# Adding the attention score mask on VectorE instead of on TensorE

## What was changed

The product that lays the mask into the bank is gone, and each score product starts its own block. VectorE adds the mask to the bank in place, with one 128x512 instruction a group (`msk`), just ahead of the group's maxima, which wait for it. The bf16 identity and its copy on VectorE are gone. The order of all other units, and of the banks, stays.

```diff
@@ -61,12 +61,12 @@
 """)
 
 DVE_ORDER = units("""
-    stats:1 wplus:0 identb:0 stats:2 xn:1 cen:0 xn:2 fve:0 ft:0 stats:0 xn:0 tab:0 tab:2 krot:2 xTe:0 krot:1 tab:1
+    stats:1 wplus:0 stats:2 xn:1 cen:0 xn:2 fve:0 ft:0 stats:0 xn:0 tab:0 tab:2 krot:2 xTe:0 krot:1 tab:1
     kcos:1 qrot:0 qrot:4 kadd:1 qcos:4 agg:0 qcos:0 qadd:4 qadd:0 cen:1 kcos:2 fve:1 kadd:2 ft:1 qrot:1 ve:0 qcos:1
     krot:0 qadd:1 kcos:0 kadd:0 zz:0 qrot:6 qcos:6 qTe:1 qadd:6 qmul:6 qrot:3 gbias:1 qcos:3 qadd:3 qmul:3 th:0
-    cen:2 gbias:2 fve:2 qrot:5 qrot:2 qcos:5 ft:2 kTe:0 qadd:5 qcos:2 mx:6 qadd:2 qrot:7 mx:3 zz:1 qTe:5 qcos:7 mx:4
-    rinv:6 qTe:2 mx:1 qadd:7 mx:5 pTe:6 rinv:4 norm:4 mx:2 th:1 rinv:5 cTe:6 cen:3 pTe:4 rinv:2 fve:3 norm:2 pTe:5
-    ft:3 rinv:1 mx:0 pTe:2 rinv:3 mx:7 cTe:4 rinv:0 norm:0 cTe:2 zz:2 rinv:7 norm:7 pTe:3 pTe:1 th:2 cen:4 fve:4
+    cen:2 gbias:2 fve:2 qrot:5 qrot:2 qcos:5 ft:2 kTe:0 qadd:5 qcos:2 msk:6 mx:6 qadd:2 qrot:7 msk:3 mx:3 zz:1 qTe:5 qcos:7 msk:4 mx:4
+    rinv:6 qTe:2 msk:1 mx:1 qadd:7 msk:5 mx:5 pTe:6 rinv:4 norm:4 msk:2 mx:2 th:1 rinv:5 cTe:6 cen:3 pTe:4 rinv:2 fve:3 norm:2 pTe:5
+    ft:3 rinv:1 msk:0 mx:0 pTe:2 rinv:3 msk:7 mx:7 cTe:4 rinv:0 norm:0 cTe:2 zz:2 rinv:7 norm:7 pTe:3 pTe:1 th:2 cen:4 fve:4
     ft:4 zz:3 pTe:0 th:3 thB:0 hb:0 gu:1 gu:2 gy:2 gst:2 gst:1 gz:2 gz:1 gg:2 so:2 gg:1 so:1 fin:1
 """)
 
@@ -161,7 +161,6 @@
 
 
         identf = sb("identf", [128, 128])
-        identb = sb("identb", [128, 128], BF16)
         maskt = sb("maskt", [128, TILES, 2, 128], BF16)
         rope_s = sb("rope_s", [128, 2, 1 + TILES, DH])
         qk_w = sb("qk_w", [128, 2, DH])
@@ -480,19 +479,15 @@
                 after_copy(eng, "qTe", s)
                 after_copy(eng, "kTe", n)
                 after_copy(eng, "kTe", n - 1)
-                after_dve(eng, "identb", 0)
-                eng.wait_ge(l_mask, 16)
                 bank_free(eng, "S", s)
                 bank = bank_of("S", s)
                 keys = kTb[:, j, 128 * (n - 1):128 * (n - 1) + 192].rearrange("p (a c) -> p a c", c=64)
                 windows = [keys[:, 0:2][:, ::-1, :], keys[:, 1:3]]
-                nc.tensor.matmul(bank[:, :].rearrange("p (u b c) -> p u b c", u=2, b=2), identb[:, :],
-                                 maskt[:, n - 1].unsqueeze(2).to_broadcast([128, 2, 2, 128]), start=True, stop=False)
                 for u in range(2):
                     for b in range(2):
                         c = 2 * u + b
                         last = nc.tensor.matmul(bank[:, 128 * c:128 * c + 128].rearrange("p (a c) -> p a c", a=2),
-                                                qT[:, s, 128 * c:128 * c + 128], windows[u], start=False, stop=(c == 3))
+                                                qT[:, s, 128 * c:128 * c + 128], windows[u], start=True, stop=True)
                 last.then_inc(pe["S"], 1)
 
             def turn_p(s):
@@ -879,8 +874,15 @@
                 nc.vector.tensor_tensor(total[rows_], bank_of(of, i)[rows_, :], swapped[rows_],
                                         ALU.add).then_inc(dv[kind], 1)
 
+            def masked(s):
+                after_pe(eng, "S", s)
+                eng.wait_ge(l_mask, 16)
+                four = bank_of("S", s)[:, :].rearrange("p (u b c) -> p u b c", u=2, b=2)
+                nc.vector.tensor_tensor(four, four, maskt[:, tile_of(s) - 1].unsqueeze(2).to_broadcast([128, 2, 2, 128]),
+                                        ALU.add).then_inc(dv["msk"], 1)
+
             def maxima(s):
-                after_pe(eng, "S", s)
+                after_dve(eng, "msk", s)
                 nc.vector.tensor_reduce(nb[:, s, :], bank_of("S", s)[:, :].rearrange("p (c n) -> p c n", c=4), AX.X,
                                         ALU.max, negate=True).then_inc(dv["mx"], 1)
 
@@ -949,9 +951,6 @@
                     nc.vector.tensor_tensor(res[:, i - 1], so[:, i - 1], xt[:, i], ALU.add).then_inc(dv["fin"], 1)
                 if kind == "wplus":
                     weights_plus_one()
-                if kind == "identb":
-                    eng.wait_ge(l_ident, 16)
-                    nc.vector.tensor_copy(identb[:, :], identf[:, :]).then_inc(dv["identb"], 1)
                 if kind == "stats":
                     stats(i)
                 if kind == "xn":
@@ -980,6 +979,8 @@
                 if kind == "qadd":
                     b = slot(T_SLOTS, i)
                     rotated("qadd", i, "Q", tile_of(i), "qcos", t1[:, b], t2[:, b])
+                if kind == "msk":
+                    masked(i)
                 if kind == "mx":
                     maxima(i)
                 if kind == "rinv":
```

## The computation

```python
xn = layernorm(x)                       # (2, 1024, 256)
q, k, v = xn @ Wq.T, xn @ Wk.T, xn @ Wv.T   # 16 query heads, 4 key heads, head size 128
q, k = rope(rms_norm(q)), rope(rms_norm(k))
q = q * 128 ** -0.5
scores = q . k                           # 4 query heads share a key head
mask = (dist >= 0) & (dist <= 64)        # dist = query position - key position
att = softmax(where(mask, scores, float32_min))
s = (att @ v) @ Wo.T
# beside it: a small network on the last token of a batch ("net"): 4 steps of
# thought += gelu(layer_norm(thought) @ d1 + b1) @ d2 + b2, broadcast through a gate
g = silu(layer_norm(xn + sigmoid(xn @ gate_w + gate_b) * (thought @ bc_w + bc_b)))
out = x + s * g
```

## Where the time went without the edit

| | before |
|---|---|
| time, median of 3 runs | 98.31 us (98.22 to 109.89) |
| the profiled execution: its own time | 99.01 us |
| its span on the slowest core (core 6) | 97.2 us (cores 94.5 to 97.2) |
| TensorE (PE) matmul busy | 87.1 us, 90% |
| VectorE (DVE) busy | 61.1 us, 63% |
| ScalarE (ACT) busy | 48.1 us, 49% |
| GpSimd (POOL) busy | 36.6 us, 38% |
| mask products (L489) | 8, the first at 49.2 us, the last at 64.7 us |
| chain that ended last | PE 77%, DMA 7%, POOL 5%, DVE 2% |

### Its profile

One profiled execution on the slowest core, in us unless ns is written; L12 is line 12 of the kernel. 1 busy time (PEld: TensorE's weight loads), 2 busy tenths in 40 slices (PEclk: granted clock), 3 DMA queues, 4 the chain that ended last, 5 costly groups with the idle time before them and its releaser, 6 DMA issues.

```text
span 97.2 us, 1626 instructions; the slowest of 8 cores (94.5 to 97.2 us)
## 1 busy us (share of the span) xinstructions
PE 87.1 (90%) x496; PEld 57.7 (59%) x496; DVE 61.1 (63%) x151; ACT 48.1 (49%) x193; POOL 36.6 (38%) x62
## 2 busy tenths in 40 slices
PE   1832999999998799999999999999999999999960
PEld 1202444344642445455978979996868776878840
DVE  0440561058999999973899996999653203219780
ACT  0520140575225659836857999999944034120110
POOL 2330230455966958844725160465000200003630
PEclk9999999999999999999999999999999999999998
DMA  2879999999999810000000000000000000000003
GB/s 62 187 180 346 300 271 337 386 224 319 291 343 324 250 56 0 0 0 0 0 0 10 0 0 0 0 0 3 7 0 0 0 0 7 0 0 0 0 3 108
DMA packets 4061, 9.76 MB, mean 100 GB/s; under 512 B 594, under 2 KB 1811, under 8 KB 3796
## 3 DMA queue, kind: packets, MB, share of 16 engines
q1 hardware_dynamic: 3760, 9.57, 32.3%
q10 hardware_dynamic: 292, 0.08, 0.5%
HBM read 8.99 MB, written 0.26 MB: 95 GB/s over the span
## 4 chain that ended last, share of the span: by engine, by line
PE 77%; DMA 7%; POOL 5%; DVE 2%; issue 2%; ACTq 1%; ACT 1%; POOLq 0%; DVEq 0%
PE bank L393 15%; PE bank L530 15%; PE bank L519 8%; PE bank L494 7%; DMA colv<-cols 7%; PE bank L414 6%; PE net L568 4%; PE net L578 4%; PE bank L474 4%; PE bank L502 4%; PE bank L489 2%; POOL t L759 2%; PE bank L445 2%; PE net L585 2%; PE bank L463 1%
## 5 line engine op out<-in xcount | busy, mean ns | idle before, releaser
L651 ACT ACTIVATE junk<-bank 128x128 bf16<-128x128 f32 (+1 forms) x44 | 11.5, 276 | 11.7 <-PE bank L393 6.7
L393 PE MATMUL bank<-Wq,xT 128*128 128x512 f32 x32 | 15.4, 604 | 0.0
L530 PE MATMUL bank<-Wo,cT 128*128 128x256 f32 x64 | 14.9, 383 | 0.0
L530 PEld LDWEIGHTS bank<-Wo,cT 128*128 128x128 f32 x64 | 11.8, 190 | 2.2 <-ACT cT L659 0.8
L667 ACT ACTIVATE prob<-bank,nb 128x128 f32<-128x128 f32 x32 | 11.3, 421 | 0.0
L651 ACT ACTIVATION_READ_ACCUMULATOR junk<-bank 128x1 f32 (+1 forms) x44 | 9.1, 206 | 0.0
L779 POOL TENSOR_TENSOR frs<-fve,neghalf 128x1 f32<-128x1 f32 x5 | 3.2, 630 | 15.3 <-DVE fve L907 15.3
L494 PEld LDWEIGHTS bank<-kTb,qT 128*128 128x128 f32 x64 | 8.4, 192 | 0.2
L494 PE MATMUL bank<-kTb,qT 128*128 128x128 f32 x64 | 8.4, 275 | 0.0
L393 PEld LDWEIGHTS bank<-Wq,xT 128*128 128x128 f32 x32 | 5.5, 190 | 4.9 <-issue 4.7
L732 POOL TENSOR_TENSOR rq<-sse,neghalf 128x4 f32<-128x4 f32 x8 | 8.1, 1015 | 0.6
(11 more groups left out here) (115 smaller groups left out, 167.0 us busy)
## 6 DMA issues: line engine op xcount, KB each, us to landing
Wq<-wq SPq DMA_DIRECT2D x4, 512.0 KB, 11.1
Wo<-wo SPq DMA_DIRECT2D x4, 512.0 KB, 20.2
d_s<-d1w SPq DMA_DIRECT2D x1, 1024.0 KB, 12.1
d_s<-d2w SPq DMA_DIRECT2D x1, 1024.0 KB, 18.1
Wk<-wk SPq DMA_DIRECT2D x2, 256.0 KB, 5.7
Wv<-wv SPq DMA_DIRECT2D x1, 512.0 KB, 8.3
Vb<-Va SPq DMA_DIRECT2D x3, 128.0 KB, 10.0
xt<-x SPq DMA_DIRECT2D x2, 128.0 KB, 2.4
```

Source lines behind the costliest of these rows:

```text
L393: last = nc.tensor.matmul(dst, xT[:, n, c, :], w[:, c, :], start=(c == 0), stop=(c == DC - 1))
L530: last = nc.tensor.matmul(projected(n), cT[:, slot(CT_SLOTS, s), 128 * h:128 * h + 128], Wo[:, G * j + h, :], start=(s == first_of(n) and ...
L651: last = nc.scalar.activation(junk[rows_, at % 2, 128 * h:128 * h + 128], bank_of(of, i)[rows_, 128 * h:128 * h + 128], ACT.Square, accum_ ...
```

## Forecast, written ahead of the run

Both TensorE and VectorE were taken as full where the change acts, with VectorE binding after it: adds of 5.8 us, less 0.8 idle and 0.8 slack, about 4.2 us late; 98.3 + 4.2 = 102.5 us, range 100.8 to 104.0.

## On the chip

Slower: a run takes 4.3% more time than it did.

| | before | after |
|---|---|---|
| time, median | 98.37 us (4 runs, 98.22 to 109.89) | 102.69 us (4 runs, 102.16 to 103.7) |
| ratio of the means, without the runs of 109.89 and 103.7 us | | 1.0427, 95% interval 1.0374 to 1.0481 |
| the profiled execution: its own time, its span | 99.01 us, 97.2 us (core 6) | 102.16 us, 100.4 us (core 0) |
| VectorE busy | 61.1 us | 66.2 us |
| chain that ended last | PE 77%, DVE 2% | PE 49%, DVE 25% |

The change costs 4.3 us.

A forecast was written before the change was run, and what follows sets the result against it.

The forecast's parts named there:

- The place: From 50 to 70 us VectorE is full, with one 0.81 us idle stretch; with the adds, TensorE waits for VectorE there.
- The price of one add: Each 128x512 add on VectorE costs 0.69 us plus a little for the maxima's wait, 0.72 us; eight make 5.8 us.
- The reserve: VectorE has 0.8 us idle to spare, so it runs about 5.0 us late after the last maxima.
- about 4.2 us late: TensorE's first output projection starts this late: VectorE's 5.0 us less 0.8 us slack behind the context copy.
- The end: Behind the first output projection TensorE is full in a fixed order, so the whole 4.2 us delay reaches the end.
- TensorE's 2 us: The eight mask products' time, about 2 us, doesn't help, as TensorE waits for VectorE in this stretch and idles instead.
- the good case: Rival: VectorE's lateness is absorbed, TensorE stays the bound, 2 us return, 96.4 us; chances: over 2% faster 0.03, within 2% 0.05.

## Looking back

### Why the prediction was right, and what in it was not

The main cause, shown: between the first maxima and the first output projection VectorE had only about 1.2 us to give, and the eight adds of 128x512 take 5.8 us there (0.73 us each from the start of an add to the start of its maxima, 0.70 and 0.71 for the last two). They moved the last maxima by 4.58 us and the first output projection by 3.94 us; that delay went through to the end, 4.36 us at VectorE's last instruction, and the kernel took 102.69 us in place of 98.37. With the same eight adds run where nobody waited for their sums, and the mask left to TensorE, the kernel still took 3.2 us more than the kernel before beside it (2.93 us at VectorE's last instruction), so it is the engine's time and not a longer dependence inside each group. With the product put back beside the adds, the first output projection came 22.83 us after the first product for a score bank in place of 22.84: what TensorE was spared had become idle time.

Point by point:

- **The place.** The prediction said that VectorE is full from 50 to 70 us and that TensorE would come to wait for it. The trace of the changed kernel shows five such waits of TensorE in that stretch, the last of 0.44 us for the context copy that the prediction named, where the kernel before shows none.
- **The price of one add.** 0.72 us was charged, 0.69 for the instruction and a little for the wait; 0.73 us was measured for six of the eight. The Trainium skill, "VectorE: DVE Perf Modes", gives in its section on the TRN2 errata (N + 151) / 0.96 ns for a 32-bit add of N elements, 691 ns for 512; this add, with a bf16 table as one operand and in place in PSUM, took 690 ns in the median. The same page, in "The DRAIN you can't avoid", found a semaphore after each of eight copies to cost nothing extra. Here the wait did cost: 0.73 us to the maxima that wait for the add, 0.59 us to those that don't, and 1.09 us over eight at the last maxima; the measurement decides.
- **The reserve.** One idle stretch of 0.8 us was counted. The adds' 5.8 us moved the last maxima by 4.6 and not 5.0, so about 1.2 us of idle time was taken back ahead of them. The slack of 0.8 us between the context copy and the first output projection gave 0.64. The term "about 4.2 us late" was therefore 3.94. With the adds in the first four groups only, and the product in the others, the first output projection came 1.76 us late, with the idle time used up and the slack untouched.
- **The end.** The prediction let the whole delay and nothing more reach the end. That step missed: 0.09 us came on up to the broadcast product, and 0.37 us between that product and the addition on VectorE behind it. The second part is no effect of the adds. The change also dropped one small copy early in VectorE's stream and the buffer it writes; with both back and all else as changed, the 0.37 us were gone. This and the overstated 4.2 us nearly cancel, which is luck, and why 102.5 us looks closer than its terms are.
- **TensorE's 2 us.** The prediction said that the 2 us of the products don't help, which held. But it read the chain of waits as saying that TensorE was a bound beside VectorE, and priced the good case at 96.4 us on that (98.3 less 2 is 96.3). With the mask left out altogether, neither product nor add, the kernel was only 0.38 us faster than the kernel before (0.34 us by the trace). That good case never existed: TensorE's products could go for almost nothing, as ScalarE and VectorE, shown busy 14.93 and 13.84 us of the 15 from 50 to 65 us, already set the pace; which of them did where isn't shown. The Trainium skill, "Trainium Kernel Development and Optimization", section "Performance Expectations", calls matmul busy time a bad metric for how close a kernel is to roofline, the limit of the hardware, because matmuls are pipelined. The traces agree that it misleads: TensorE shows 4.00 us busy of 4.00 in a stretch from which its mask products could be taken for almost nothing.

What stays open: what holds the addition behind the broadcast up by 0.37 us. Two loads on the DMA queues for instructions lie near that moment in the changed kernel, but both are shown only after the addition has started (at 89.4 and 89.7 us on core 4, the addition at 89.08), so nothing shows them holding it up; and one of them also lies there with the copy back. Nor was it taken apart whether the dropped copy or its dropped buffer matters, or whether ScalarE or VectorE set the pace before the change. Nor was it tried to move VectorE's other work out of the stretch with the adds kept.

### What to carry to other kernels

Price a move of work between two full engines by the engine that receives it: count its spacing per instruction, here an extra 0.14 us where the next one waits for it, and subtract only the idle stretches that really lie in the window and the slack at the first consumer that TensorE meets. Don't credit the engine that gives, unless leaving that work out altogether has shown a gain: here 2 us of products on an unbroken chain were worth 0.34 us. And put the kernel's intervals from one landmark to the next beside its total; here they repeated to 0.04 us over eight cores, where the totals of one kernel scattered by 1 us or more, and showed effects of a tenth of a microsecond.

### What the runs showed of the hardware

- Two VectorE instructions of 128x512 in a row start 0.59 to 0.61 us apart though each is shown as 0.68 to 0.69 us long; where the second waits for the first it is 0.70 to 0.73 us.
- Taking one small copy out of VectorE's stream, and its buffer with it, made one instruction some 80 us later start 0.37 us later than it does with both back, on all eight cores alike (2.35 us of idle time ahead of it in place of 1.98). A difference of a few tenths between two kernels can thus come from something other than the work that was moved.
- A mean granted clock of about 0.94 doesn't mean that the clock was low everywhere. With product and add together, on core 0 (0.948), it was 0.83 from 20 to 30 us, 0.81 from 30 to 40 us, 0.85 behind 92.3 us, and 1.00 in the stretch studied here. So that stretch was as long on the four cores with the low mean, 22.83 us from the first mask product to the first output projection, as on the four with the full clock, 22.83 to 22.84 us; the time was lost ahead of it and behind it.
